# Order and queues of the first loads, and identity products on TensorE, in a gated cross-attention and mixture-of-experts layer

**Profiler page.** The page is one execution under the profiler, slowest core; times in us unless marked ns, Lnnn a source line. Parts: engine busy times, 40 slices in busy tenths (PEclk is TensorE's granted clock), DMA queues, the critical chain, the costliest instruction groups (busy, mean ns, idle before and its releaser), DMA issues.

```text
span 304.1 us, 6562 instructions
## 1 busy us (share of the span) xinstructions
PE 274.8 (90%) x1746; PEld 246.3 (81%) x1747; DVE 239.4 (79%) x691; ACT 160.7 (53%) x414; POOL 172.6 (57%) x234
## 2 busy tenths in 40 slices
PE   2899989999999999999996668988799999999994
PEld 1788767998897898999886657877699899999883
DVE  0489989899899789899989565479877777777684
ACT  1452475656666566564453433654455555566731
POOL 8012225777758886897855876648544344444430
PEclk9999999999999999999999999999999999999999
DMA  6999994123359999923121122323343434446796
GB/s 185 361 288 314 306 293 140 41 77 100 103 167 302 312 286 318 270 69 106 35 70 56 59 81 90 105 56 86 90 118 111 123 96 122 121 114 167 249 325 232
DMA packets 45006, 49.74 MB, mean 164 GB/s; under 512 B 3928, under 2 KB 41650, under 8 KB 44978
## 3 DMA queue, kind: packets, MB, share of 16 engines
q1 hardware_dynamic: 39938, 39.37, 45.5%
q0 software_dynamic: 3408, 8.46, 8.1%
q10 hardware_dynamic: 1632, 1.57, 1.5%
HBM read 21.67 MB, written 28.64 MB: 165 GB/s over the span
## 4 chain that ended last, share of the span: by engine, by line
PE 60%; DVE 24%; issue 8%; ACT 4%; DMA 2%; SPq 1%; ACTq 0%; DVEq 0%
PE bank L1401 7%; PE bank L1403 6%; PE bank L1402 5%; PE scores_ps L1401 5%; PE scores_ps L1403 4%; PE scores_ps L1402 4%; DVE row_max L1146 3%; DVE probs L1152 3%; DVE row_sum L1136 3%; PE bank L1347 3%; DVE pT_lo L1129 3%; PE scores_ps L1438 2%; PE bank L1598 2%; DMA Wq_sb<-in_L_xattn_Wq_dram 2%; PE bank L1438 2%
## 5 line engine op out<-in xcount | busy, mean ns | idle before, releaser
L699 POOL DMA_INDIRECT routed_dram<-probs,sct_idx x39 | 38.1, 977 | 49.3 <-ACT probs L911 46.8
L649 POOL TENSOR_TENSOR probs<-probs,row_inv 128x1024 f32<-128x1024 f32 x16 | 30.5, 1909 | 26.4 <-DVE row_inv L1140 26.3
L613 POOL DMA_INDIRECT rows_dram<-xn,slot_i x32 | 32.0, 1000 | 14.0 <-issue 10.5
L1401 PE MATMUL bank<-AB_hi,pT_hi 128*128 128x256 f32 x128 | 37.0, 289 | 2.4 <-DVE pT_lo L1129 2.4
L1403 PE MATMUL bank<-AB_hi,pT_lo 128*128 128x256 f32 x128 | 35.8, 279 | 0.0
L1402 PE MATMUL bank<-AB_lo,pT_hi 128*128 128x256 f32 x128 | 35.7, 279 | 0.0
L768 ACT ACTIVATE probs<-probs 128x1024 f32<-128x1024 f32 x16 | 17.0, 1061 | 29.5 <-DVE probs L1152 25.4
L1401 PE MATMUL scores_ps<-AB_hi,xnT_hi 128*128 128x512 f32 x64 | 27.0, 421 | 2.5 <-DVE xnT_lo L1122 2.3
L1401 PEld LDWEIGHTS bank<-AB_hi,pT_hi 128*128 128x128 f32 x128 | 24.1, 188 | 3.0 <-issue 2.9
L1403 PE MATMUL scores_ps<-AB_hi,xnT_lo 128*128 128x512 f32 x64 | 25.3, 395 | 0.0
L1402 PE MATMUL scores_ps<-AB_lo,xnT_hi 128*128 128x512 f32 x64 | 25.3, 395 | 0.0
(11 more groups left out here) (248 smaller groups left out, 876.6 us busy)
## 6 DMA issues: line engine op xcount, KB each, us to landing
rows_dram<-pad_rows SPq DMA_DIRECT2D x10, 1040.0 KB, 16.5
rows_dram<-pad_rows SPq DMA_DIRECT2D x8, 780.0 KB, 12.2
AB_free<-routed_dram SPq DMA_DIRECT2D x8, 512.0 KB, 6.4
probs<-rows_dram SPq DMA_DIRECT2D x30, 130.0 KB
raw_buf<-in_L_ffn_Wg_dram SPq DMA_DIRECT2D x8, 192.0 KB, 2.5
raw_buf<-in_L_ffn_Wu_dram SPq DMA_DIRECT2D x8, 192.0 KB, 2.6
out_dram<-x_sb ACTq DMA_DIRECT2D x6, 256.0 KB, 2.9
pT_hi<-rows_dram SPq DMA_DIRECT2D x9, 130.0 KB
```

Of the source, the lines that this page charges most:

```text
L613: nc.gpsimd.indirect_dma_start(rows_dram[:, :], bass.IndirectOffsetOnAxis(ap=slot_i[:, t, k:k + 1], axis=0), xn2[:, t % KEEP, :], None).th ...
L649: nc.gpsimd.tensor_tensor(pr, pr, row_inv[:, :].unsqueeze(2).to_broadcast([P, H, KV]), ALU.mult).then_inc(norm_done, 1)
L699: nc.gpsimd.indirect_dma_start(routed_dram[:, :], bass.IndirectOffsetOnAxis(ap=sct_idx[(k - 2) % (2 * RING)][:, 0:1], axis=0), y_sb[ks][:, ...
L1401: nc.tensor.matmul(out_ap, a_hi, b_hi, start=first, stop=False)
```

**Old kernel.**

- median of 3 runs: 305.51 us (304.73 to 306.84)
- span of the profiled execution: 304.1 us
- TensorE (PE) busy: 274.8 us, 90%
- VectorE (DVE) busy: 239.4 us, 79%
- ScalarE (ACT) busy: 160.7 us, 53%
- GpSimd (POOL) busy: 172.6 us, 57%
- chain that ended last: PE 60%, DVE 24%, issue 8%, ACT 4%, DMA 2%
- queue q1 (SyncE's loads and stores): 39.37 MB
- queue q10 (ScalarE's): 1.57 MB

**Task.**

```python
# x (2, 1024, 256), ctx (2, 64, 256), H = 16 heads of DH = 64, all float32
q = einsum('bsd,dhf->bshf', layernorm(x), Wq) + bq ; q = q / sqrt(DH)
k = einsum('bsd,dhf->bshf', ctx, Wk) + bk
v = einsum('bsd,dhf->bshf', ctx, Wv) + bv
att = einsum('bhqk,bkhf->bqhf', softmax(q @ k), v)
x = x + tanh(g_xattn) * (einsum('bqhf,hfd->bqd', att, Wo) + bo)
# then x + tanh(g_ffn) * (shared expert + top-2 of 8 experts)(layernorm(x))
```

**Change tried.** TensorE starts with seven products of the identity with itself into a PSUM tile that nothing reads. The second half of Wq is issued right behind the first on SyncE's queue; the context, the three biases and the four small loads are issued by ScalarE on its own queue. The context is transposed after the first half of Wq, into another PSUM bank, and VectorE copies it among the column sums; TensorE waits for these copies only ahead of Wk's projection.

```diff
+WARM = 7
 # SyncE
-            load_heads(Wq_sb, Wq, 0, ld_q)
-            sp.dma_start(ctx_sb[:, :], ctx_kv.rearrange("b s d -> (b s) d")).then_inc(ld_ctx, 16)
-            for j, b_in in enumerate((bq, bk, bv)):
-                sp.dma_start(bias_rows[j * HP:(j + 1) * HP, :],
-                             b_in.rearrange("(c p) f -> c (p f)", p=2)).then_inc(ld_ctx, 16)
-            load_heads(Wq_sb, Wq, 1, ld_q)
+            for g in range(NG):
+                load_heads(Wq_sb, Wq, g, ld_q)
...
-            sp.dma_start(gates[:, 0:1], g_xattn.partition_broadcast(P)).then_inc(ld_misc, 16)
-            sp.dma_start(gates[:, 1:2], g_ffn.partition_broadcast(P)).then_inc(ld_misc, 16)
-            sp.dma_start(bo_row[:, :], bo.partition_broadcast(1)).then_inc(ld_misc, 16)
-            sp.dma_start(expert_b[:, :], expert_bias.partition_broadcast(P)).then_inc(ld_misc, 16)
 # ScalarE, ahead of its first work: the eight loads taken out above
+            act.dma_start(ctx_sb[:, :], ctx_kv.rearrange("b s d -> (b s) d")).then_inc(ld_ctx, 16)
+            for j, b_in in enumerate((bq, bk, bv)):
+                act.dma_start(bias_rows[j * HP:(j + 1) * HP, :],
+                              b_in.rearrange("(c p) f -> c (p f)", p=2)).then_inc(ld_ctx, 16)
+            act.dma_start(gates[:, 0:1], g_xattn.partition_broadcast(P)).then_inc(ld_misc, 16)
...
 # VectorE
-            dve.wait_ge(ctxT_ps, 1)
-            nc.vector.tensor_copy(ctxT[:, :, :], bank[0][:, 0:KC * P].rearrange("p (k s) -> p k s", k=KC)).then_inc(ctxT_done, 1)
-
-            nc.vector.tensor_scalar(bias_cols[:, 0:HP], bank[0][:, 256:256 + HP], DH ** -0.5 / D, None, ALU.mult).then_inc(ctxT_done, 1)
-            nc.vector.tensor_copy(bias_cols[:, HP:3 * HP], bank[0][:, 256 + HP:256 + 3 * HP]).then_inc(ctxT_done, 1)
-            dve.wait_ge(ctxT_done, 3)
-
             for j in range(HP // 2):
                 dve.wait_ge(wqT_ps, j + 1)
                 nc.vector.tensor_reduce(q_sum[:, 2 * j:2 * j + 2], ...)
+                if j == 0:
+                    dve.wait_ge(ctxT_ps, 1)
+                    nc.vector.tensor_scalar(bias_cols[:, 0:HP], bank[5][:, 256:256 + HP], DH ** -0.5 / D, None, ALU.mult).then_inc(ctxT_done, 1)
+                    dve.wait_ge(ctxT_done, 1)
                 dve.wait_ge(q_sum_done, j + 1)
                 nc.vector.scalar_tensor_tensor(out=q_beta[:, 2 * j:2 * j + 2], ...)
+                if j == 1:
+                    nc.vector.tensor_copy(ctxT[:, :, :], bank[5][:, 0:KC * P].rearrange("p (k s) -> p k s", k=KC)).then_inc(ctxT_done, 1)
+                    nc.vector.tensor_copy(bias_cols[:, HP:3 * HP], bank[5][:, 256 + HP:256 + 3 * HP]).then_inc(ctxT_done, 1)
 
             dve.wait_ge(zeroed, 2)
+            dve.wait_ge(ctxT_done, 3)
 # TensorE
+            def transpose_ctx():
+
+                pe.wait_ge(ld_ctx, 16 * 4)
+                nc.tensor.transpose(bank[5][:, 256:256 + 3 * HP], bias_rows[:, :], ident[0:3 * HP, 0:3 * HP])
+                for k in range(KC):
+                    mm = nc.tensor.transpose(bank[5][:, k * P:(k + 1) * P], ctx_sb[:, k * P:(k + 1) * P], ident[:, :])
+                mm.then_inc(ctxT_ps, 1)
+
             pe.wait_ge(const_step, 5)
-            pe.wait_ge(ld_ctx, 16 * 4)
-            for k in range(KC):
-                nc.tensor.transpose(bank[0][:, k * P:(k + 1) * P], ctx_sb[:, k * P:(k + 1) * P], ident[:, :])
-            nc.tensor.transpose(bank[0][:, 256:256 + 3 * HP], bias_rows[:, :], ident[0:3 * HP, 0:3 * HP]).then_inc(ctxT_ps, 1)
-            pe.wait_ge(ctxT_done, 3)
+            for n in range(WARM):
+                nc.tensor.matmul(scores_ps[:, 0:P], ident[:, :], ident[:, :], start=True, stop=True)
...
             for j in range(HP // 2):
+                if j == HP // 4:
+                    transpose_ctx()
                 if j % NG == 0:
                     pe.wait_ge(ld_q[j // NG], 16)
...
+            pe.wait_ge(ctxT_done, 3)
             project(Wk_sb, [(s, 16) for s in ld_k])
```

More of the change, by code:

```diff
@@ L710, in _ @@
         def _(act):
+            act.dma_start(ctx_sb[:, :], ctx_kv.rearrange("b s d -> (b s) d")).then_inc(ld_ctx, 16)
[3 more added lines that the diff above has]
+            act.dma_start(gates[:, 0:1], g_xattn.partition_broadcast(P)).then_inc(ld_misc, 16)
+            act.dma_start(gates[:, 1:2], g_ffn.partition_broadcast(P)).then_inc(ld_misc, 16)
+            act.dma_start(bo_row[:, :], bo.partition_broadcast(1)).then_inc(ld_misc, 16)
+            act.dma_start(expert_b[:, :], expert_bias.partition_broadcast(P)).then_inc(ld_misc, 16)
             def norm_x(n):
```

**After the run.** The kernel now needs 0.65% less time.

| | before | with the change |
|---|---|---|
| median | 305.44 us (304.06 to 307.13, 20 runs) | 303.27 us (301.80 to 305.36, 20 runs) |
| ratio to before, 95% interval | | 0.9935 [0.9915, 0.9955] |
| span of the profiled execution | 304.1 us | 302.8 us |
| end of Wk's projection in it | 16.44 us | 15.56 us |

What follows compares the result with a forecast made beforehand. The prediction took one TensorE chain through Wq and Wk to set the pace up to 23 us; 1.4 us from earlier loads plus 1.0 us from faster projection saves 2.4 us, forecast 303.1 us, range 301.5 to 304.9.

Steps and rivals of the forecast that it cites:

- second term: TensorE's slow start: identity products from about 1.7 to 5 us bring the fast rate, Wk's projection 1.0 us shorter.
- the opening's projection of Wk sets the pace of what is behind it: Up to 23 us one TensorE chain sets the pace; a microsecond saved before 16.44 us reaches the end whole.
- Wk lands and its projection starts 1.4 us earlier: Wk's halves land at 10.3 and 11.6 us, so its projection starts 1.4 us earlier than at 11.68.
- The context and its transposes are not in that chain: moving them behind Wq buys only room in the queue: TensorE's opening: the context work is outside the pacing chain; moving it was given no saving of its own.
- the identity products give 1.0 us: Products before Wq's halves bring TensorE's fast rate; shorter transposes stay hidden by Wk's landing, Wk's projection gives 1.0 us.
- short waits for loads can make TensorE slow again: Condition on the opening's saving: 2.4 us if such waits do not slow TensorE, 1.4 us if they do.
- ScalarE might be held for 6.75 us by a gate load: Strongest other side: ScalarE held twice, WqT ready near 18.5 us, folded products 2 us late, about 307.6 us; no separate chance.

Runs made afterwards that it cites:

- the first experiments: The first four follow-ups: the change without identity products, the kernel before with products alone, the change with small loads back, the change with five more products; kernel before 304.83 us.

**Why the prediction was right, and which of its steps were not.**

The change made the kernel 0.65% faster, ratio 0.9935 [0.9915, 0.9955], 303.27 us; 303.1 had been forecast. The main cause is the new order: the second half of Wq and Wk are issued about 1.5 us earlier because no small load stands ahead of them, and TensorE takes the context after the first half of Wq instead of before it. With this order and none of the identity products the kernel took 302.97 us, ratio 0.9925 [0.9894, 0.9956]. The forecast added 1.4 us for the earlier start of Wk's projection and 1.0 us for a faster one, the latter by the products. In the kernel without products both sizes came: the projection started 1.38 us earlier and was 0.90 us shorter. So the sum was right in size, and in part by luck, as its second term was put down to the wrong part of the change.

- **That the opening's projection of Wk sets the pace of what is behind it** held as far as the attention goes. In eight traces its end lay between 13.30 and 17.23 us, and the sixteenth exponential started 145.86 to 145.96 us after it in all of them. That the saving reaches the end whole, as forecast, is not shown (see below).
- **That Wk lands and its projection starts 1.4 us earlier** held: 10.12 instead of 11.68 us. Its second half, forecast for 11.6 us, landed at 12.0 in the kernel with five more products ahead of the projection, where it was the last thing waited for. The Trainium skill, "DMA: Bandwidth & Descriptors", section "Issuing engines are not separate DMA queues", says that loads of different issuing engines run on the same 16 DMA engines and interleave, so that spreading them saves issue time only. The traces agree: what was gained is the 1.5 us of issue, and a stretch of low DMA rate came with the four small loads from either queue (101 to 183 GB/s at 7 to 11 us from ScalarE's with the change, 139 GB/s at 18 to 20 us from SyncE's before).
- **"The context and its transposes are not in that chain: moving them behind Wq buys only room in the queue"** failed. With the loads moved and TensorE's and VectorE's order left alone, the kernel took 305.62 us, ratio 1.0026 [1.0000, 1.0052]: the biases landed at 6.94 us, behind the first half of Wq, and TensorE's in-order wait for them headed the chain: it took up Wq only at 8.63 us, where the change does at 5.28. The reordering on TensorE is what lets the earlier issue pay. The reordering without the loads was not run; in the trace before, TensorE had done with the first half of Wq and stood idle for 0.94 us until the second landed, so by that trace it would move nothing.
- **That the identity products give 1.0 us** failed. Added alone to the kernel before they gave 0.9988 [0.9951, 1.0025], with Wk's projection ending at 17.23 us and not earlier than 16.44; and the change without them was not measurably slower than with them. Two things took their gain. In the change without products TensorE, started by Wq's landing at 5.4 us, was busy almost without a break up to Wk, so Wk's projection ran fast in 3.86 us with no product ahead of it. And with the products the transposes ended sooner, only for TensorE to wait 1.42 us for Wk; in the profiled execution the granted clock was at 0.50 from 11 to 13 us after that wait and the projection took 5.44 us. The forecast had named this loss as a condition, priced it at the 1.0 us, and bet on the other side. The Trainium skill, "TensorE: Matmul & The Clock Gate", section "What's actually happening", states that the throttled rate is the default and that activity releases it. Three of the four traces with products ahead of the transposes agree: the first eight transposes took 1.94 us in the change without products and 1.09 to 1.13 us in these three, but still 1.87 us in the profiled execution of the change, where only the second eight were fast (1.04 us).
- **That short waits for loads can make TensorE slow again**, the forecast's condition, was tested: with five more products in the wait of 1.42 us the clock stayed at 1.00 in the opening traced. It earned nothing that the times show (303.35 us, ratio 0.9940 [0.9906, 0.9974]), as the second half of Wk then ended the wait, at 12.02 us.
- **That ScalarE might be held for 6.75 us by a gate load** did not come: its two gate loads took 0.36 and 0.64 us to issue. SyncE was held again, for 6.21 us from 7.19 us on, but by another load, one of x. So the hold is not a gate load's own cost; a full queue on SyncE would fit, which no run tested.
- **Not foreseen:** with the four small loads issued early on ScalarE's queue, the DMA engines moved only 101 to 183 GB/s from 7 to 11 us. With these four put back behind Wo on SyncE's queue the rate was 293 to 431 GB/s, Wk's projection ended at 13.30 us, and the kernel took 302.41 us, ratio 0.9906 [0.9872, 0.9941]. Without the products the same step moved the end of the projection only from 14.16 to 14.14 us: the dip costs time only when TensorE is ready early.

What stays open is how the medians come about. In the profiled execution the opening gives 0.88 us, while the medians differ by 2.2. This execution is not a typical one: of the change's 20 it has the lowest mean granted clock, 0.985, and with 304.52 us the second longest time. The clock missing from 10 to 14 us is 1.7 us' worth, 0.006 of the mean. So the 14 executions with a mean clock of 0.995 or more cannot have had all of it; their median is 303.0 us, that of the other six 304.2. Their openings were not traced. The kernel before has such executions too: on the chip of the first experiments 17 of 34 had a mean below 0.995 (median 305.3 us, the other 17 304.3), while all 12 of the change without products, beside them, had 0.996 or more. Part of the measured gain may thus be clock kept, in the opening or elsewhere; which, these executions do not show.

Nor do the parts behind the attention add up. From the sixteenth exponential to the table of the experts' tiles (written at 193.57 us before, at 191.48 with the change) the trace of before needed 31.17 us and that of the change 30.05, six other traces 29.25 to 29.27, among them two (the kernel before with the products alone, and with the loads' new order alone) that take the context first as the kernel before does. In the trace of the change the granted clock fell once more here, to 0.67 and 0.77 in the two stretches from 180 to 186 us, which would fit its excess; in that of before it stayed at 1.00. From the table to the end the four traces with the earliest openings needed 111.6 to 112.8 us, the other four 110.5 to 111.9 (before 110.5, the change 111.3): some of what the opening saves may be lost there. No run tested it.

**What to carry to other kernels.**

Moving a load to another queue changes when it is issued; the low DMA rate came with the four small loads from either queue. Find the moment at which the critical load is in flight and keep loads of many tiny pieces out of it. When loads are reordered, the in-order engine that consumes them has to be reordered with them, or its wait for the demoted load becomes the new head of the chain. Products that only keep TensorE busy can pay where its next work follows at once (0.84 us of the opening in the traces with the small loads put back, not shown in the times); ahead of a wait of one or two microseconds, measure before counting them.

**What the hardware showed that was not expected.**

- After a wait of 1.42 us TensorE's granted clock was at its lower level, 0.50, from 11 to 13 us; in the kernel with the products alone it went there in a wait of 2.16 us and stayed from 9 to 15 us, though TensorE was busy again from 9.73. A wait of 0.79 us behind the same transposes, with the four small loads back on SyncE's queue, left it at 1.00.
- At the very start the profile prints a granted clock of 1.00 while transposes run at little more than half their later rate (with the change 1.87 us for the first eight, then 1.04): the rate is to be read from the durations there.
- With four loads of 0.5, 0.5, 1.0 and 4.0 KB issued early, more than half of the DMA rate was gone for four microseconds: on average 159 GB/s with them and 382 without, from 7 to 11 us. The engines were not taken up by them: the packets of the small loads' queue add up to 3.7% of their time, and those of the weights' queue to 48.4%, against 103.8 without them there. Why the engines stood idle is open.
